# A pairwise bilinear tower on one core: shifted rows placed by DMA over DRAM, one-hot lookups rebuilt, sums in bursts of four

**Profile.** The page is one execution under the profiler, slowest core; times in us unless marked ns, Lnnn a source line. Parts: engine busy times, 40 slices in busy tenths (PEclk is TensorE's granted clock), DMA queues, the critical chain, the costliest instruction groups (busy, mean ns, idle before and its releaser), DMA issues.

```text
span 851.9 us, 17186 instructions
## 1 busy us (share of the span) xinstructions
PE 749.6 (88%) x6416; PEld 510.9 (60%) x6416; DVE 679.3 (80%) x895; ACT 238.7 (28%) x501; POOL 498.5 (59%) x516
## 2 busy tenths in 40 slices
PE   1566788999989998899989998799989999899998
PEld 1443466666656665566656675566656666566665
DVE  3499999779896889668897799668897798966674
ACT  2265321332313231232312322132313323132211
POOL 6777777777777776477627774367636776000000
PEclk9998799999999999899999999899999999999999
DMA  7277441101111121111111121111211111000000
GB/s 218 58 224 199 124 149 32 29 14 28 28 40 20 15 38 28 29 15 15 38 32 20 15 37 26 23 19 14 39 21 31 14 27 25 3 7 1 2 1 1
DMA packets 29731, 36.15 MB, mean 42 GB/s; under 512 B 11080, under 2 KB 21072, under 8 KB 29520
## 3 DMA queue, kind: packets, MB, share of 16 engines
q1 hardware_dynamic: 13264, 26.58, 10.6%
q0 software_dynamic: 16384, 8.42, 7.4%
HBM read 34.89 MB, written 0.07 MB: 41 GB/s over the span
## 4 chain that ended last, share of the span: by engine, by line
PE 68%; DVE 18%; issue 7%; ACT 5%; DMA 1%; SPq 0%; DVEq 0%; ACTq 0%
PE z_ps L439 21%; PE t_ps L425 18%; PE mlp_ps L459 14%; DVE prod L687 10%; PE turn_ps L378 6%; PE hot_ps L391 3%; DVE oh L668 3%; DVE W L652 2%; PE turn_ps L370 2%; ACT S L563 2%; DVE picked L674 2%; PE hot_ps L401 1%; ACT h L582 1%; PE hot_ps L408 1%; ACT S L568 1%
## 5 line engine op out<-in xcount | busy, mean ns | idle before, releaser
L347 POOL DMA_INDIRECT E<-in_tbl,idx x512 | 498.3, 973 | 225.3 <-issue 219.8
L687 DVE TENSOR_TENSOR prod<-t_ps,X 128x1024 f32<-128x1024 f32 (+1 forms) x440 | 504.6, 1170 | 131.7 <-PE t_ps L425 128.9
L425 PE MATMUL t_ps<-S,W 128*128 128x256 f32 x1680 | 285.8, 297 | 29.2 <-DVE prod L687 27.9
L425 PEld LDWEIGHTS t_ps<-S,W 128*128 128x128 f32 x1680 | 232.2, 195 | 68.4 <-DVE prod L687 40.9
L439 PE MATMUL z_ps<-prod,pick 128*32 128x256 f32 x3360 | 244.6, 393 | 0.1
L439 PEld LDWEIGHTS z_ps<-prod,pick 128*32 128x32 f32 x3360 | 93.8, 110 | 93.4 <-issue 31.4
L563 ACT ACTIVATE S<-turn_ps 128x512 fp32r<-128x512 f32 x128 | 76.5, 598 | 236.6 <-PE turn_ps L378 236.5
L459 PE MATMUL mlp_ps<-z,stage 128*128 128x256 f32 x392 | 101.8, 383 | 8.1 <-ACT h L582 8.1
L668 DVE TENSOR_SCALAR oh<-qp,cols 128x256 fp32r<-128x256 f16 x256 | 81.4, 361 | 8.1 <-PE hot_ps L391 7.6
L378 PE MATMUL turn_ps<-HL,moves 128*128 128x256 f32 x256 | 65.4, 339 | 20.5 <-ACT S L563 7.0
L391 PE MATMUL hot_ps<-oh,T 128*128 128x256 f32 x256 | 61.2, 329 | 25.2 <-DVE oh L668 19.2
(11 more groups left out here) (41 smaller groups left out, 273.2 us busy)
## 6 DMA issues: line engine op xcount, KB each, us to landing
stage<-in_m SPq DMA_DIRECT2D x26, 480.0 KB, 4.3
E<-in_tbl,idx POOLq DMA_INDIRECT x512, 2.4
qp<-qp_rows SPq DMA_DIRECT2D x32, 256.0 KB, 3.2
stage<-in_w SPq DMA_DIRECT2D x1, 1792.0 KB
z<-in_hot SPq DMA_DIRECT2D x1, 1024.0 KB, 6.4
dense<-in_dense SPq DMA_DIRECT2D x8, 128.0 KB, 2.1
stage<-in_w SPq DMA_DIRECT2D x1, 512.0 KB
prod<-in_moves SPq DMA_DIRECT2D x1, 432.0 KB, 3.6
```

The source lines that it names most:

```text
L347: pool.indirect_dma_start(out=E[:, e, bt, s * EMB:(s + 1) * EMB], out_offset=None, in_=tables[f], in_offset=bass.IndirectOffsetOnAxis(ap=i ...
L425: last = pe.matmul(t_ps[:, (g + par) % 2, a, :], W[:, end - P:end], S[:, S_SLOT[n], a, :], start=True, stop=True)
L687: nc.vector.tensor_tensor(prod[:, g % PROD_RING, 0:size, :], t_ps[:, (g + par) % 2, 0:size, :], X[:, x_slot(m, par), :].unsqueeze(1).broad ...
```

**Starting point.**

- median of 3 runs: 852.21 us (851.05 to 854.49)
- profiled execution: 853.79 us, span 851.9 us, mean granted clock 0.978
- TensorE matmul busy: 749.6 us (88%), 6416 instructions
- TensorE weight load busy: 510.9 us (60%)
- VectorE busy: 679.3 us (80%)
- ScalarE busy: 238.7 us (28%)
- GpSimd busy: 498.5 us (59%)
- DMA: 36.15 MB, 42 GB/s over the span
- chain that ended last: TensorE 68%, VectorE 18%, issue 7%, ScalarE 5%, DMA 1%

**Task.**

```python
e = jnp.stack([tbl_f[ids[:, f]] for f in range(40)], axis=1)      # 2048 x 40 x 32
iidx, jidx = jnp.triu_indices(40, k=1)
z = jnp.einsum('bpd,pde,bpe->bp', e[:, iidx, :], bilinear_matrices, e[:, jidx, :])
h = jnp.concatenate([z, dense_ctx], axis=1)
h = jnp.maximum(h @ W_top1 + b_top1, 0.0)
h = jnp.maximum(h @ W_top2 + b_top2, 0.0)
y = h @ W_top3
```

**Patch.**

- The spread by TensorE and ScalarE is gone: S of each block is made by DMA. ScalarE writes the head of the whole turned block, VectorE its tail (all 128 partitions), SyncE writes both to a DRAM scratch in 1 KB rows, waits for them, and reads them back as 4 KB rows, twice, into S (512 KB). S has four places instead of three, HL two instead of one.
- Turns come 6 to 8 steps ahead of a block's first step, of blocks 0 to 3 in the chunk before (steps 40, 49, 51, 53).
- The gathered rows E have 4 places instead of 8; the scratch parameter of the dynamic DMA is 4096 instead of 8192.
- The small tables lie with four rows to a partition row, head and tail as two matmuls: per field 2 one-hot tiles (before 4), 4 matmuls (before 4). From the second chunk on ScalarE builds the one-hot tiles (|q - row|, then relu(1 - x)). The masked result is moved to its place by four 32-column matmuls, in fp32, once for each block.
- Sums are made for four steps at a time (before two), the product ring has 5 places (before 4), units of the top layers come one or two to a step (before two or three in every second).

```diff
-QT = 4
-QROWS = QT * P
+WAYS = 4
+QT = 2
-PROD_RING = 4
-S_SLOT = [0, 1, 2, 0, 1, 0, 2, 0, 1, 2]
+PROD_RING = 5
+BURST = 4
+E_RING = 4
+HL_RING = 2
+S_RING = 4
+S_SLOT = [0, 1, 2, 3, 0, 1, 2, 0, 1, 3]
-TURN_STEP = {3: 2, 4: 6, 5: 10, 6: 15, 7: 21, 8: 28, 9: 36}
-SPREAD_STEP = {2: (0, 1), 3: (4, 5), 4: (8, 9), 5: (12, 13), 6: (17, 18), 7: (24, 25), 8: (31, 32), 9: (39, 40)}
-NEXT_TURN = 50
+TURN_STEP = {4: 4, 5: 8, 6: 14, 7: 21, 8: 29, 9: 37}
+FIRST_TURN_STEP = {3: 2, 4: 7, 5: 12, 6: 17, 7: 23, 8: 30, 9: 38}
+NEXT_TURN_STEP = {0: 40, 1: 49, 2: 51, 3: 53}
-MLP_PART = dealt(MLP_UNITS, [(step, 3 if step < 11 else 2) for step in range(3, NG, 2)])
+MLP_PART = dealt(MLP_UNITS, [(step, 0 if step % 4 == 2 else 2 if step % 4 == 3 and step < 17 else 1) for step in range(3, 34)]
+                 + [(step, 1) for step in range(35, NG) if step % 4 in (0, 3)])
...
+            def load_s(c, n):
+                slot, ring = S_SLOT[n], n % HL_RING
+                sp.wait_ge(tails, turn_of(c, n) + 1)
+                for part in range(2):
+                    sp.dma_start(t_rows[n, part].rearrange("d a b -> a d b"), HL[:, ring, part, :].bitcast(F32)).then_inc(rows_out[ring], FULL)
+                sp.wait_ge(rows_out[ring], (turn_of(c, n) // HL_RING + 1) * 2 * FULL)
...
+                sp.dma_start(S[:, slot, :, :].rearrange("p a b -> p (a b)").bitcast(F32),
+                             t_rows[n].rearrange("h d a b -> (h d) (a b)").unsqueeze(0).broadcast_to([2, P // 2, PER * CHUNK])
+                             ).then_inc(s_in[slot], FULL)
...
-            def spread_half(c, n, half):
-                if half == 0:
-                    pe.wait_ge(tails, c * GATHERED + n - HOT + 1)
-                pe.wait_ge(turn_free, turn_use(c, n) + 1 + half)
-                for s in range(2):
-                    last = pe.matmul(turn_ps[:, s * CHUNK:(s + 1) * CHUNK], spread[:, 2 * half + s, :],
-                                     HL[:, half, :], start=True, stop=True)
-                last.then_inc(spread_done, 1)
...
+                if n < HOT:
+                    for s in range(PER):
+                        last = pe.matmul(turn_ps[s * EMB:(s + 1) * EMB, 0:CHUNK], place, picked[:, s, :], start=True, stop=True)
...
+                terms = [(t, part) for t in range(QT) for part in range(2)]
+                for t, part in terms:
+                    last = pe.matmul(hot_ps[:, f % 2 * CHUNK:(f % 2 + 1) * CHUNK], T[:, f, t, part, :], oh[:, f % OH_RING, t, :],
+                                     start=((t, part) == terms[0]), stop=((t, part) == terms[-1]))
...
                 if m == 0:
-                    if n < HOT:
-                        pe.wait_ge(hot_kept, c * HOT_KEPT + 3 * n + 2)
-                    else:
-                        pe.wait_ge(turn_free, turn_use(c, n) + 3)
+                    slot = S_SLOT[n]
+                    pe.wait_ge(s_in[slot], (c * S_USES[slot] + S_RANK[n] + 1) * FULL)
...
-                    if step % 2 == 1 and step >= 3:
-                        for g in (step - 3, step - 2):
+                    if step % BURST == 1 and step > BURST:
+                        for g in range(step - BURST - 1, step - 1):
                             sum_pairs(c, g, first)
...
+            def build(c, f):
...
+                for t in range(QT):
+                    last = nc.scalar.activation(apart[:, t, :], qp[:, f // 2 % 2, 0, f % 2, :], ACT.Abs, bias=minus_q[:, t:t + 1])
+                last.then_inc(apart_done, 1)
...
+                nc.scalar.activation(oh[:, f % OH_RING, :, :], apart[:, :, :], ACT.Relu, bias=1.0, scale=-1.0).then_inc(oh_built, 1)
...
-                low, high = slice(0, P // 2), slice(P // 2, P)
-                nc.vector.tensor_tensor(HL[high, 0, :], X[low, x_slot(n, 0), :], HL[low, 0, :].bitcast(F32), ALU.subtract)
-                nc.vector.tensor_tensor(HL[low, 1, :], X[high, x_slot(n, 0), :], HL[high, 1, :].bitcast(F32),
+                nc.vector.tensor_tensor(HL[:, n % HL_RING, 1, :], X[:, x_slot(n, par), :], HL[:, n % HL_RING, 0, :].bitcast(F32),
                                         ALU.subtract).then_inc(tails, 1)
...
-    nc = bacc.Bacc("TRN2", target_bir_lowering=False, num_devices=1, dynamic_dma_scratch_size=8192)
+    nc = bacc.Bacc("TRN2", target_bir_lowering=False, num_devices=1, dynamic_dma_scratch_size=4096)
```

More of the change, by code:

```diff
@@ L58 @@
 FULL = 16
-PROD_RING = 4
-S_SLOT = [0, 1, 2, 0, 1, 0, 2, 0, 1, 2]
+PROD_RING = 5
+BURST = 4
+E_RING = 4
+E_USES = GATHERED // E_RING
+HL_RING = 2
+S_RING = 4
+S_SLOT = [0, 1, 2, 3, 0, 1, 2, 0, 1, 3]
+S_RANK = [S_SLOT[:n].count(S_SLOT[n]) for n in range(BLOCKS)]
+S_USES = [S_SLOT.count(slot) for slot in range(S_RING)]
 X_SLOTS = BLOCKS + 1
@@ L93, with turns_at @@
 assert SPLIT_BY[-1] + SPLIT_AFTER[-1] == PIECES
-TURN_STEP = {3: 2, 4: 6, 5: 10, 6: 15, 7: 21, 8: 28, 9: 36}
-SPREAD_STEP = {2: (0, 1), 3: (4, 5), 4: (8, 9), 5: (12, 13), 6: (17, 18), 7: (24, 25), 8: (31, 32), 9: (39, 40)}
-NEXT_TURN = 50
[L101 to L112, removed]
-BUILD_LEAD = 3
[L114 to L123, removed]
+TURN_STEP = {4: 4, 5: 8, 6: 14, 7: 21, 8: 29, 9: 37}
+FIRST_TURN_STEP = {3: 2, 4: 7, 5: 12, 6: 17, 7: 23, 8: 30, 9: 38}
+NEXT_TURN_STEP = {0: 40, 1: 49, 2: 51, 3: 53}
+def turns_at(step, first, last):
+    own = [(0, n) for n, at in (FIRST_TURN_STEP if first else TURN_STEP).items() if at == step]
+    return own + [(1, n) for n, at in NEXT_TURN_STEP.items() if at == step and not last]
+LOOK_UP_STEP = {19: 0, 20: 1, 24: 2, 25: 3, 41: 4, 42: 5, 45: 6, 46: 7}
+BUILD_LEAD = 3
+BUILD_AFTER = {step - BUILD_LEAD: f for step, f in LOOK_UP_STEP.items()}
+MASK_AFTER = {21: 0, 26: 1, 43: 2, 46: 3}
+OH_RING = 2
+Z_TWICE = 3
 def z_place(T, par):
@@ L195, in build_tower @@
         assert RAW_RING * RAW <= ZT * HID1 + H1T * HID2
[L196 to L201, removed]
+        hot_raw = z[:, 0:len(SMALL), :].rearrange("p f (t w) -> p f t w", t=QT)
         ids_int = h1[:, 0, 0:P].bitcast(I32)
@@ L221, in build_tower @@
         dense_in = sem("dense_in")
-        gathered = [sem(f"gathered{s}") for s in range(GATHERED)]
+        gathered = [sem(f"gathered{s}") for s in range(E_RING)]
         slot_taken = sem("slot_taken")
@@ L234, in build_tower @@
         turned = sem("turned")
-        spread_done = sem("spread_done")
         turn_free = sem("turn_free")
         tails = sem("tails")
+        rows_out = [sem(f"rows_out{s}") for s in range(HL_RING)]
+        s_in = [sem(f"s_in{s}") for s in range(S_RING)]
+        apart_done = sem("apart_done")
         oh_built = sem("oh_built")
@@ L249, in build_tower, with turn_of, mask_of, look_up_of @@
         mlp_kept = sem("mlp_kept")
[L252 to L259, removed]
+        def turn_of(c, n):
+            return c * BLOCKS + n
+        def mask_of(c, k):
+            return c * 2 * HOT + k
+        def look_up_of(c, f):
+            return c * PER * HOT + f
         block = ctx.enter_context(nc.Block())
@@ L278, in load_qp @@
                 if c or k >= 2:
-                    sp.wait_ge(masked, masks_of(c) + k - 1)
+                    sp.wait_ge(masked, mask_of(c, k) - 1)
                 sp.dma_start(qp[:, k % 2, :, :, :], t_qp[c, k].partition_broadcast(P)).then_inc(qp_in[k % 2], FULL)
+            def load_s(c, n):
[4 more added lines that the diff above has]
+                sp.wait_ge(rows_out[ring], (turn_of(c, n) // HL_RING + 1) * 2 * FULL)
+                if S_RANK[n]:
+                    before = max(m for m in range(n) if S_SLOT[m] == slot)
+                    sp.wait_ge(t_ready, c * NG + FIRST[before] + before + 1)
+                elif c:
+                    before = max(m for m in range(BLOCKS) if S_SLOT[m] == slot)
+                    sp.wait_ge(t_ready, (c - 1) * NG + FIRST[before] + before + 1)
+                sp.dma_start(S[:, slot, :, :].rearrange("p a b -> p (a b)").bitcast(F32),
+                             t_rows[n].rearrange("h d a b -> (h d) (a b)").unsqueeze(0).broadcast_to([2, P // 2, PER * CHUNK])
+                             ).then_inc(s_in[slot], FULL)
             def store_y(c):
@@ L306, in _ @@
             load_qp(0, 3)
+            load_s(0, 0)
             load_ids(1)
             load_dense(0)
-            for n in range(RAW_RING, 7):
+            load_s(0, 1)
+            for n in range(RAW_RING, 6):
                 load_piece(n)
+            load_s(0, 2)
             load_qp(1, 0)
             load_qp(1, 1)
-            for n in range(7, PIECES):
+            for n in range(6, 10):
                 load_piece(n)
+            load_s(0, 3)
+            for n in range(10, 15):
+                load_piece(n)
+            load_s(0, 4)
+            for n in range(15, 20):
+                load_piece(n)
+            load_s(0, 5)
+            for n in range(20, 25):
+                load_piece(n)
+            load_s(0, 6)
+            for n in range(25, PIECES):
+                load_piece(n)
+            load_qp(1, 2)
             sp.wait_ge(weights_split, PIECES)
@@ L326, in _ @@
```

(194 more changed lines are left out.)

135 lines of the change are left out of this document (45 added, 90 removed).

**Predicted.** TensorE was taken to bound the steady chunks, about 99 us each; about 14 us less work there, with 1 to 2 us of late landings, left 12 us saved in each of seven chunks: 852 - 84 = 768 us, range 735 to 812.

**Outcome.** The kernel now needs 82.5% more time.

The changed kernel takes 1555.55 us (median of 4 runs, 1552.93 to 1559.65) against 852.14 us: the ratio is 1.825, with a 95% interval of 1.819 to 1.831. It is slower by 703 us, where 84 us less were predicted.

A forecast was written before the change was run, and what follows sets the result against it.

The forecast's parts named there:

- the price of a landing: S path through two DMAs: write about 3.2 us, read 4.3 us or more, after 1.5 us of copies, against 9 to 11 us.
- late landings: S blocks arriving after their first step is due: a few expected, costing 1 to 2 us a chunk.
- the strongest way to a slower kernel: 7.5 MB of rows a chunk crowd the DMA engines, S about 2 us late per block, gathers slow; about 870 us; slower 0.08.
- start and first chunk: Kernel start and first chunk, taken as bound by weight loading and splitting: left as they are, saving counted for seven chunks only.
- 14 us less of TensorE in a chunk: TensorE, steady chunks: spread, looked-up blocks' spread, placing, lookups and switching together save about 14 us of 99.
- 12 us less of time: Seven chunks: each was to save 12 us, 84 us in all.
- the lookups: TensorE, 32 matmuls a chunk, four in a row instead of two: to fall from 7.7 us by some 2 us.
- the top layers in single units: TensorE: single top-layer units, together with longer bursts, save perhaps 1 us of switching.
- the longer bursts of sums: TensorE: longer bursts, together with single top-layer units, save perhaps 1 us of switching.
- a spread pair: Spread on TensorE, removed by the change: 65.4 us in all, 8.2 us a chunk, counted as saved.
- the 71 us predicted: VectorE loses 10 us a chunk of one-hot tiles and 2 to 3 us of tails, staying below TensorE, near 71 us.
- hardly any slack: GpSimd: 64 gathers of 1.25 us make 80 us a chunk, with four places instead of eight, against an 85 us chunk.

**Why the prediction was wrong.**

**The cause.** The kernel takes 1555.6 us and not 768 because each block of S, the copy that TensorE's transforms read, is read back from DRAM by a DMA whose outermost dimension is 2, and that runs on 2 of the 16 DMA engines: 512 KB took 12.8 us at a DMA share of 0.16, with two 4 KB packets in flight at a time (159 ns each) and 2 semaphore updates at the landing. With only this read unrolled into two DMAs of 64 partitions, same bytes, same 4 KB rows, the read took about 4 us at a share of 0.63 to 0.70, with 16 updates for each DMA, and the kernel 951.1 us. Two DMAs that keep the 2 outermost left it at 1559.7 us. That the 2 is a broadcast does not matter by itself: a load that is broadcast with 128 outermost gets 16 updates. So 604 of the 703 us are this read and what waited behind it. The write, with outermost dimension 4, took 4.2 us with 4 updates for each of its two DMAs; as one DMA with 128 outermost it took 2.4 us with 16, and with that and the reads in rows of 1 KB the kernel took 830.2 us, 2.6% under the kernel of before. The rule of the Trainium skill ("DMA: Bandwidth & Descriptors", section "Why a DMA increments its semaphore by 16 and not by 1") gives 2, 4 and 16 engines for these forms; the updates counted in the traces agree.

**The step that failed: the price of a landing.** I took 3.2 us for the write and "4.3 us or more" for the read from DMAs of 256 and 480 KB in the trace of before, which have 128 partitions outermost. The write took 4.3 us and the read 12.8. I compared bytes and not access patterns. The diff shows `.broadcast_to([2, ...])` and "a d b" outermost; none of the rows that I priced from has such a form.

**The second part of the same step: a landing is not paid once.** I set one write and one read against the 9 to 11 us between the turn (transpose) of a block and its first use. But all of it goes through SyncE's one queue, and SyncE waits for each write. Behind a 12.8 us read a write took 14 to 15 us, the 1 KB store of y 12.6 us and a 480 KB weight piece 15.1 instead of 4.3 us. Ten blocks a chunk with one serial round of about 18 us (4.3 and 12.8 and the copies) are an estimated 180 us, and a chunk took 183.3 us. In the trace the rounds are of two kinds: about 16 us where the next write already waits behind a read, and 20 to 24 us where TensorE has to wait for S before it makes the next turn. The check that was missing is this product, ten times the round trip against the length of a chunk. For late landings I had allowed 1 to 2 us a chunk. Whether the queue of another engine for the writes would have helped was not tried. I named late landing as the strongest way to a slower kernel, at 870 us, with each block 2 us late because 7.5 MB of rows a chunk would crowd the DMA engines. That S lands late was right; the reason and the size were not. The same bytes on 16 engines landed in about 4 us, and on 2 engines the read alone took 8.5 us more than its price.

**The start.** I left start and first chunk as they were. Until SyncE loads the dense inputs of the second chunk, the changed kernel took 312.8 us and the kernel of before 161.2: 151 of the 699 us between the two profiled spans are lost there, where weight pieces stand in the queue behind reads and took 15.1 us (median) and not 4.3.

**What followed from it.** GpSimd's gathers waited 756 us for TensorE's turns, which free their places: they followed TensorE and did not hold it up. In a write that queued behind a read TensorE was busy for 3.46 of 14.40 us, and its granted clock was 0.50, the 1.2 GHz level. Over the kernel the clock was 0.755, a transform matmul took 353 ns on average instead of 297, and TensorE was busy for 810.6 us; the same 6160 instructions took 685.4 us in the kernel with both transfers mended. This is a consequence: it went away with the waits.

**The work on the engines.** I predicted 14 us less of TensorE in a chunk and 12 us less of time. With the placing of S left out, so that the engines' work is all there and no block waits for its DMA, the kernel took 791.4 us and a chunk 87.4 us, 10.3 us less than before. TensorE's busy time fell by 72.5 us (749.6 to 677.1), 9.1 us a chunk. The term was too large in two ways. First, some of its parts: added up group by group, the matmuls fell from 872 to 775 us, 12.1 us a chunk; the lookups gave back 1.3 us and not 2, and the top layers in single units rose by 2.1 us a chunk, which eats most of the 2.8 us that the longer bursts of sums gave. Second, and by reckoning only, busy times of small groups can't be added up: the groups of before sum to 872 us, but their union is 749.6 us, since the modelled end of each lies over the start of the next. In the trace of before a spread pair of 0.50 us let the next transform start 0.33 us after it did, so by this estimate 128 pairs gave back some 42 us and not 65.4. A chunk of before also took 97.7 us and not 99. VectorE fell to 589.4 us, 73.7 us a chunk, near the 71 us predicted.

**Where the other 39 us lie.** The kernel with both transfers mended takes 830.2 us, 39 us more than without the DMA path; the two profiled spans are 41 us apart. 4.1 us a chunk (91.5 against 87.4) in six chunks are 25 us; in the trace the transforms of a chunk wait about 4 us for S. Another 19 us are lost before the dense inputs of the second chunk are loaded (183.65 us against 164.62), where SyncE's program issues weight pieces and S blocks in turn, and a piece must wait until the block before it has been written. After the load for the last chunk it is 3 us the other way. How much of the first chunk's loss is order of issue and how much shared engines was not tried.

**What held.** TensorE stays busier than VectorE once S arrives in time (677.1 us busy against 589.4). That GpSimd would have hardly any slack did not come to matter: in the kernel without the DMA path it still waited 32 us in 400 for turns, about 7 us a chunk. ScalarE stayed far from any limit (207 us).

**What to carry to other kernels.**

Before a DMA is priced by its bytes, look at the outermost dimension of both its sides: a factor of 2 there (a broadcast) made the landing almost three times as long here, 12.8 us for 4.5, and a factor of 4 (a split of the partitions) twice as long, 4.85 us for 2.43, all from the first issue. The number of updates that the DMA's semaphore gets at the landing shows it in a trace: 2, 4 or 16 here. Unroll such a dimension into several DMAs, or lay the scratch out so that the partitions come first. Then multiply the whole round trip (write, wait, read) by the number of times that one queue makes it in a period, and compare that with the period, not only with the lead of one transfer.

**What was not expected of the hardware.**

- A read on 2 engines holds up whatever has a share on those two, and only that share. A 256 KB load issued 3.7 us after a read (at 751.32) had 14 of its 16 semaphore updates 2.9 us later; the last two came at 761.04 and 761.11 us, 0.6 us after the read's own (760.43 and 760.50), 9.8 us after the issue. Of the two DMAs of a write issued from 823.00 us on, behind a read that landed at 835.6, half of each one's four updates came by 829.7 and the rest from 837.0 to 838.6. The 1 KB store of y has a single update at its landing, 0.2 us after the read's: hence its 12.6 us.
- The bytes did not crowd: with both transfers mended the queue moved the same 89 MB in about half the time, at a mean of 119 GB/s for the whole kernel (gathers included) and 248 GB/s in one stretch of 2.9 us at the end of a read. The 256 KB loads of lookup values took 3.2 us before (median) and 3.4 us even in the changed kernel, in which a weight piece took 15.1.
- 128 KB reads in 1 KB rows, four at a time, landed no later than two of 256 KB in 4 KB rows: 4.1 us from the first issue (494.09) to the last landing (498.23), against 4.5 us (451.41 to 455.94) in the kernel with only the read mended.
